# Experts stage of a graph layer: row loads issued five tiles ahead instead of four

**Trace summary.** One profiled execution on the slowest core, in us unless ns is written; L12 is line 12 of the kernel. 1 busy time (PEld: TensorE's weight loads), 2 busy tenths in 40 slices (PEclk: granted clock), 3 DMA queues, 4 the chain that ended last, 5 costly groups with the idle time before them and its releaser, 6 DMA issues. The chain is left out here.

```text
span 4168.1 us, 74857 instructions
## 1 busy us (share of the span) xinstructions
PE 3359.6 (81%) x20075; PEld 2439.3 (59%) x20075; DVE 2938.6 (71%) x7452; ACT 1438.5 (35%) x4413; POOL 2774.9 (67%) x2528
## 2 busy tenths in 40 slices
PE   7677777345888888888788888888887599999984
PEld 6455555243444444444435666666665599999874
DVE  8899999785666666666656666666666855555666
ACT  2355555453111111111102333333333455555532
POOL 0388888653777777777777777777775155555553
PEclk9677778655999999999959999999999899999997
DMA  2111111386444444444434444444444222222366
GB/s 82 18 3 3 3 3 3 88 270 197 126 125 123 125 125 123 125 125 125 123 100 134 151 151 151 151 150 151 151 151 139 80 70 69 70 70 70 127 241 232
DMA packets 283326, 471.45 MB, mean 113 GB/s; under 512 B 94311, under 2 KB 180076, under 8 KB 283247
## 3 DMA queue, kind: packets, MB, share of 16 engines
q0 software_dynamic: 139776, 272.64, 24.5%
q1 hardware_dynamic: 131423, 189.44, 13.3%
q10 hardware_dynamic: 12050, 8.45, 0.6%
HBM read 349.06 MB, written 122.65 MB: 113 GB/s over the span
## 5 line engine op out<-in xcount | busy, mean ns | idle before, releaser
L1638 POOL DMA_INDIRECT rows<-table,idx x1664 | 1673.0, 1005 | 507.8 <-issue 428.9
L2086 PE MATMUL ps_seg<-rows,pick 128*128 128x256 f32 x3328 | 1065.0, 424 | 337.5 <-DMA rows<-table,idx 325.7
L1921 DVE TENSOR_TENSOR acc<-acc,ps_seg 128x256 f32 x1664 | 698.1, 420 | 612.6 <-PE ps_seg L2086 501.4
L2086 PEld LDWEIGHTS ps_seg<-rows,pick 128*128 128x128 f32 x3328 | 572.0, 196 | 751.7 <-DMA rows<-table,idx 638.9
L771 POOL DMA_INDIRECT records<-sort_rec,sort_addr x280 | 527.6, 1884 | 259.8 <-DVE sort_rec L874 157.2
L1763 DVE TENSOR_SCALAR pick<-iota_row,loc,ewt 128x128 f32<-128x128 f32 x1680 | 520.2, 361 | 4.0
L2543 POOL DMA_INDIRECT y_rows<-arena,idx x204 | 257.3, 1261 | 281.7 <-DVE arena L2590 264.8
L2675 PE MATMUL ps_h<-arena,up_now 128*128 128x128 f32 x3264 | 409.6, 280 | 0.0
L926 PE MATMUL ps_out<-acc 128*128 128x240 bf16 x1568 | 279.7, 363 | 142.9 <-DVE acc L860 142.7
L2675 PEld LDWEIGHTS ps_h<-arena,up_now 128*128 128x128 f32 x3264 | 390.8, 196 | 1.9 <-ACT arena L2558 0.3
L2659 PE MATMUL ps_y<-down_now,arena 128*128 128x256 f32 x1632 | 387.7, 381 | 0.0
(11 more groups left out here) (395 smaller groups left out, 4831.0 us busy)
## 6 DMA issues: line engine op xcount, KB each, us to landing
rows<-table,idx POOLq DMA_INDIRECT x1664, 2.8
acc<-y_rows SPq DMA_DIRECT2D x20, 896.0 KB, 8.2
xn<-xn_dram SPq DMA_DIRECT2D x100, 128.0 KB, 2.2
xT_dram<-xT SPq DMA_DIRECT2D x98, 128.0 KB, 2.1
xn<-xT_dram SPq DMA_DIRECT2D x49, 256.0 KB, 3.5
skip<-skip_dram SPq DMA_DIRECT2D x49, 256.0 KB, 4.0
x_rows<-acc SPq DMA_DIRECT2D x49, 256.0 KB, 2.5
ffn_rows<-kv SPq DMA_DIRECT2D x49, 256.0 KB, 2.3
```

The source lines that it names most:

```text
L1638: pool.indirect_dma_start(out=rows[:, t, :], out_offset=None, in_=k.table, in_offset=bass.IndirectOffsetOnAxis(idx[:, h, t:t + 1], 0), bou ...
L1921: dve.tensor_tensor(here, here, sums(u), ALU.add).then_inc(added[u], 1)
L2086: last = pe.matmul(sums(t), pick[:, h, t, :], rows[:, t, :], start=True, stop=True)
```

**Old kernel.**

| what | us |
|---|---|
| time, median of 3 runs | 4166.63 |
| the profiled execution's own time | 4169.92 |
| its span | 4168.1 |
| first gather of the stage starts | 3308.9 |
| last tile's products start | 4122.4 |
| from one tile's transposes to the next's, 3862.30 to 3880.97, five tiles | 3.73 |
| a gather from issue to landing, min / median / max | 2.7 / 2.8 / 6.4 |
| a chunk's load of `y_rows` (896 KB) from issue to landing, median | 8.2 |

**Computes.**

```python
mu = jnp.mean(x, axis=-1, keepdims=True)
var = jnp.mean(jnp.square(x - mu), axis=-1, keepdims=True)
xn = (x - mu) * jax.lax.rsqrt(var + EPS) * gamma + beta
logits = jnp.einsum('bsd,de->bse', xn, Wr) + br
top_vals, top_idx = jax.lax.top_k(logits, 2)
w = jax.nn.softmax(top_vals, axis=-1)
...
for e in range(8):
    h = jax.nn.gelu(jnp.einsum('bsd,dh->bsh', xn, W1[e]) + b1[e], approximate=False)
    y_e = jnp.einsum('bsh,hd->bsd', h, W2[e]) + b2[e]
    y = y + y_e * w_full[..., e, None]
```

**Modification.** GpSimd's trip t issues the gather of tile t+5, in place of t+4, ahead of the scatter of tile t; a fifth gather is issued before the first trip. The ring still has four buffers, so the buffer is that of tile t+1. VectorE's copy of the row numbers for tile t+5 into `idx` stands now at the end of its trip t, behind the bias of tile t-1, and waits for the transposes of tile t+1. Which column of `idx` is used by which scatter is the same.

```diff
                 def body(t, u, i):
-                    if not (isinstance(t, int) and t + X_UNROLL >= X_TILES):
-                        gather(t + X_UNROLL, u)
+                    if not (isinstance(t, int) and t + 1 + X_UNROLL >= X_TILES):
+                        gather(t + 1 + X_UNROLL, (u + 1) % X_UNROLL)
 
                     pool.wait_ge(y_done, t + 1)
                     pool.sem_inc(held, 1)
@@
                 for u in range(X_UNROLL):
                     gather(u, u)
+                gather(X_UNROLL, 0)
                 trips(pool, body)
@@
+                def next_indices(t, u):
+
+                    dve.wait_ge(x_done, t + 1)
+                    dve.tensor_copy(idx[:, u:u + 1, :], ids[:, bass.ds(t + X_UNROLL, 1), :]).then_inc(idx_done, 1)
+
@@
-                    dve.wait_ge(x_done, t + 1)
-                    dve.tensor_copy(idx[:, u:u + 1, :], ids[:, bass.ds(t + X_UNROLL, 1), :]).then_inc(idx_done, 1)
-                    if not (isinstance(t, int) and t == 0):
+                    if isinstance(t, int) and t == 0:
+                        next_indices(0, 0)
+                    else:
                         finish(t - 1, 1 - slot, 2 * i + (u - 1) // 2 if u > 0 else 2 * i - 1)
+                    if not (isinstance(t, int) and t + 1 == X_TILES):
+                        next_indices(t + 1, (u + 1) % X_UNROLL)
```

**Estimate beforehand.** TensorE was taken to set the experts stage's pace; of 42 us lost to late gathers (32 waits, 10 slow products), 40% was taken back, leaving about 26 us gained: 4141 us, range 4122 to 4161 us.

**After the run.** Change in run time: -0.62%.

| kernel | median us | runs | range |
|---|---|---|---|
| before | 4163.22 | 5 | 4157.91 to 4172.19 |
| changed | 4134.78 | 5 | 4133.40 to 4138.40 |

The ratio is 0.9938 with a 95% interval of 0.9927 to 0.9949: 28.4 us, or 0.6%, faster. The changed kernel's profiled execution has a span of 4135.1 us, against 4168.1 us.

What follows compares the result with a forecast made beforehand.

Steps and rivals of the forecast that it cites:

- Nothing is to be gained before 3880 us.: Experts stage until about 3880 us: TensorE is 99% busy at full clock, a tile taking 3.73 us, so no gain.
- 42 us hang on late gathers: Experts' last fifty tiles: about 32 us of TensorE waits for rows, plus 10 us of first products taking 3.34, not 1.95 us.
- The bursts make the gathers late.: Last fifty tiles, beside the chunks' loads and stores: DMA engines are 68% busy and some gathers land too late.
- No work is added; the copy only moves into idle time.: VectorE in the experts stage: the row numbers' copy moves behind the bias, into idle time, with no work added.
- 40% of the 42 us is taken back, by scatters and by the chunks' chain.: Beside the chunks: other transfers with the same deadline take back 40%, leaving a gain of about 26 us.
- 17 us against 17.4 us of room: Chunks' chain: issuing and landing stores and loads takes about 17 us; four undisturbed tiles between uses of a half leave 17.4.
- Each burst stops TensorE as long through VectorE, and nothing is gained.: Beside the chunks: bursts stop TensorE equally at scatters or chunk landing; about 4165 us; within 0.3% was given 0.18.

**Why the prediction was right, and where one step was not.**

**The outcome.** The change was forecast to save about 26 us, to 4141 us within 4122 to 4161 us; it saved 28.4 us (4163.22 to 4134.78 us). The main cause is shown: each gather now goes out one tile, 3.73 us, earlier relative to the tile that needs it, and this hides the bursts of chunk loads that had made gathers late. In the traces TensorE's waits for gathered rows fell from 32.1 us in 15 to 2.1 us in 2, although the gathers beside the chunks landed no sooner than before (4.2 us in the mean in both). With the new VectorE order alone, and gathers four ahead, the kernel took 4171.3 us and waited 33.3 us for rows; so between two kernels with that order the lead gives 36.5 us.

**"Nothing is to be gained before 3880 us."** Right but for about 2 us. From 3400 to 3800 us TensorE was 98.7% to 100% busy in each 100 us of the kernel before and 100% in the changed one, at full granted clock in both. The two waits for rows that went there are 1.9 us together; what made those gathers late was not looked into.

**"42 us hang on late gathers": 32 us of waits and 10 us of slow products behind them.** Near the truth. With the chunks' loads cut to one block of seven, the kernel with four ahead took 37.0 us less than before, and the one with five ahead 42.1 us less; the cut also frees scatters and chunks, so it does not measure the gathers alone. The second part of the sum is in the clock: in 3950 to 4050 us the granted clock was 0.93 before and 1.00 after. Behind six of the waits of before, of 2.2 to 5.0 us, the first product had taken 3.1 to 3.6 us; behind two others, of 2.96 and 3.05 us, it took 2.05 us. Of the ten waits of TensorE that the changed kernel's trace shows beside the chunks, the longest but one is 2.86 us and the product behind it took 2.05 us; only the last, of 4.20 us, has a product of 2.86 us behind it. A second trace of the changed kernel has one slow product, of 3.52 us, behind a wait of 1.68 us, and a granted clock of 0.97 from 3950 to 4000 us. So the length of the wait alone does not tell which product is slow.

**"The bursts make the gathers late."** Right, but for those 1.9 us: with small loads the four-ahead kernel's waits for rows fell from 32.1 to 3.0 us, and the change was worth 5.1 us (4125.8 to 4120.7 us) in place of 28.4. The Trainium skill's page "DMA: Bandwidth & Descriptors", section "Queues, rings and completion order", says that each DMA engine takes turns between the queues with work, a packet at a time. The traces agree as far as they go: the chunks' loads come from SyncE's queue and the gathers from GpSimd's, and in the kernel before the longest landing among the gathers that the profile's view times, one in four, rose from 2.9 us without chunk loads to 6.4 us beside them. No row here shows the turns themselves.

**"No work is added; the copy only moves into idle time."** This step failed. VectorE's new order alone, with the gathers as before, took 8.5 us more than before (4171.28 against 4162.81 us, ratio 1.0023, interval 1.0014 to 1.0033). It was counted as zero. What makes it cost that is open. Its trace shows VectorE waiting 16.2 us for scatters in place of 8.2, and a scatter's issue on GpSimd taking 1.73 us beside the chunks in place of 1.59, but single traces of these kernels differ by several microseconds: the stage differed by only 1.1 us between the two traces (811.2 and 810.1 us), while the medians differ by 8.5, the profiled execution of before (4169.92 us) lying 6.7 us above its median.

**"40% of the 42 us is taken back, by scatters and by the chunks' chain."** The size came out (42 less 28 is 14 us, where 16 us was allowed), in part by luck, since the sum has no term for the new order. Scatters: with four buffers for the scattered tiles in place of two, and no wait of VectorE for a scatter left in the trace, the kernel took 4130.5 us against 4136.3 us for the changed one beside it, 5.8 us. What is left from there to the changed kernel with small chunk loads (4120.7 us) is 9.8 us. Whether that is the chunks' landing, or whether some of the 8.5 us that the new order cost with gathers four ahead is still paid, is not shown: the order's cost was measured in one kernel only, and with small loads none of it showed. The chunks' chain waits in the changed kernel too, 6.9 us in one trace and 0.8 us in another; with four buffers, and so a faster TensorE, VectorE's waits for chunks were 9.4 and 10.6 us. The estimate of 17 us against 17.4 us of room was thus near the truth: as the tiles come closer to 3.73 us, the chunk's landing is the next to end last. What it costs in time was not measured apart from the rest of the loads' effect: with small loads the changed kernel took 4120.7 us, 14 us less than with full ones.

**"Each burst stops TensorE as long through VectorE, and nothing is gained."** This rival is real as a mechanism but not in size. TensorE's waits ahead of the first product add up to 14.4 us in one trace of the changed kernel and 9.5 us in the other, against the 30 us of waits for rows that went. One of the largest, 2.86 us, went through a scatter (2.00 us) and a chunk (1.68 us) on VectorE.

**What to carry to other kernels.**

When waits come in bursts, compare the buffer's lead with the longest landing, not with the median: here the median landing of a gather beside the chunks was 3.4 us and the longest 7.1 us, and one more tile of lead, 3.73 us, without another buffer, saved 28 us. A ring of four buffers carries a gather five tiles ahead here, because its buffer has been emptied by the transposes before the gather's turn comes in GpSimd's queue; check who frees a buffer, and when, before adding one. When a view times only some of the transfers, ask which: one in four, where the bursts too come once in four tiles, shows whatever that one meets. Then look for the transfers that share the same deadline (here scatters and chunk loads), because they take back a part, and time the reordering that the longer lead needs by itself.

**What was not expected of the hardware.**

- The DMA engines' share rose from 0.61 and 0.69 to 0.76 and 0.80 (3950 to 4000 and 4000 to 4050 us) once TensorE no longer waited, and yet the mean landing of all gathers beside the chunks stayed at 4.2 us. It fell to 3.2 us (kernel before) and 3.1 us (changed) with the chunks' loads cut to one block of seven.
- Moving one copy of 128x2 numbers (0.15 to 0.36 us) to another place in VectorE's trip cost 8.5 us in 204 tiles with nothing else changed and gathers four ahead. The Trainium skill's page "SBUF — State Buffer", section "SBUF: two separate sides", says that some VectorE copies lock GpSimd out while it writes the descriptors of its transfers. The changed kernel's timeline is in line with it. The first scatter below was issued while VectorE stood idle (4008.10 to 4009.77 us), the second (4014.03 to 4016.60 us) beside VectorE's adds and weight copies, which ended at 4015.72 us:

```profile
4008.94 1.02 POOL L2543 DMA_INDIRECT y_rows<-arena,idx  x1 [2.45 <-DVE idx L2596]
...
4014.03 2.57 POOL L2543 DMA_INDIRECT y_rows<-arena,idx  x1 [2.48 <-DVE idx L2596]
```

Two scatters do not show the lock, and whether the 8.5 us went there was not tried.
